# A two-layer attention and feed-forward kernel: one unrolled order of functions, gates in rows and six batches, head rsqrt on VectorE, 101 unread products

**Profile.** One profiled execution on the slowest core, in us unless ns is written; L12 is line 12 of the kernel. 1 busy time (PEld: TensorE's weight loads), 2 busy tenths in 40 slices (PEclk: granted clock), 3 DMA queues, 4 the chain that ended last, 5 costly groups with the idle time before them and its releaser, 6 DMA issues.

```text
span 526.1 us, 14975 instructions
## 1 busy us (share of the span) xinstructions
PE 404.0 (77%) x4694; PEld 329.2 (63%) x4726; DVE 380.6 (72%) x1641; ACT 296.4 (56%) x791; POOL 291.0 (55%) x377
## 2 busy tenths in 40 slices
PE   2566857596988889796969696979797979775655
PEld 1455736384767767685858585858685857653633
DVE  1656475878797988888888888888879797756330
ACT  3231416365675758575757575757575765675530
POOL 5505262647474747475757667575756575853221
PEclk9995658676696969696969697978788787789776
DMA  3201020100102020202020110102010101001000
GB/s 95 61 1 40 3 60 1 35 28 10 34 22 62 22 62 20 60 20 60 20 60 20 42 37 28 52 20 60 20 41 22 42 2 41 18 26 40 22 20 20
DMA packets 36588, 17.76 MB, mean 34 GB/s; under 512 B 2908, under 2 KB 36547, under 8 KB 36547
## 3 DMA queue, kind: packets, MB, share of 16 engines
q1 hardware_dynamic: 36546, 17.25, 11.5%
HBM read 13.05 MB, written 4.19 MB: 33 GB/s over the span
## 4 chain that ended last, share of the span: by engine, by line
PE 61%; DVE 17%; issue 14%; ACT 2%; POOL 2%; SPq 1%; DMA 1%; POOLq 0%; DVEq 0%; ACTq 0%
PE banks L1441 4%; PE banks L1451 4%; PE banks L1263 3%; PE banks L1483 3%; PE banks L1350 3%; DVE part_tmp L1135 3%; DVE part_tmp L1147 3%; PE banks L1337 3%; PE banks L1359 3%; PE banks L1297 3%; PE banks L1304 3%; PE banks L1289 3%; PE banks L1266 3%; PE banks L1345 2%; PE banks L1360 2%
## 5 line engine op out<-in xcount | busy, mean ns | idle before, releaser
L1399 PE MATMUL banks<-q_t,ctx_t 32*64 32x64 f32 x512 | 21.1, 267 | 37.7 <-DVE max_log L1140 37.7
L731 ACT ACTIVATE prob<-scm,neg_max 128x64 f32<-128x64 f32 x64 | 17.0, 336 | 47.9 <-DVE neg_max L1166 47.9
L1399 PEld LDWEIGHTS banks<-q_t,ctx_t 32*64 32x64 f32 x512 | 18.6, 171 | 40.2 <-issue 40.2
L503 POOL TENSOR_TENSOR h_rstd<-h_var,half_power 128x8 f32<-128x8 f32 x16 | 30.0, 1875 | 24.6 <-DVE h_var L971 24.6
L560 POOL TENSOR_TENSOR pg<-prob,gauss 128x256 f32<-128x256 f32 x16 | 11.6, 727 | 50.2 <-DVE prob L1199 50.2
L1263 PE MATMUL banks<-row_cols,parts 128*128 128x512 bf16 x32 | 20.3, 633 | 24.4 <-DVE parts L1154 23.4
L445 POOL TENSOR_TENSOR var_eps_c<-mv_c,eps_col 128x4 f32<-128x4 f32 x16 | 3.2, 203 | 58.8 <-DVE mv_c L847 58.8
L1226 DVE SCALAR_TENSOR_TENSOR weights<-banks,decay 128x512 f32<-128x512 f32 x16 | 11.1, 692 | 28.9 <-PE banks L1441 15.3
L1266 PEld LDWEIGHTS banks<-parts,pick_row 128*128 128x128 bf16 x256 | 19.8, 136 | 17.7 <-issue 17.7
L1359 PE MATMUL banks<-w_mix,x_now 128*128 128x128 f32 x128 | 28.2, 305 | 1.6 <-ACT k_relu L671 1.6
L507 POOL TENSOR_TENSOR h_rstd<-h_var,half_power 128x8 f32<-128x8 f32 x16 | 27.4, 1714 | 0.0
(11 more groups left out here) (226 smaller groups left out, 1461.6 us busy)
## 6 DMA issues: line engine op xcount, KB each, us to landing
x_all<-in_x_dram SPq DMA_DIRECT2D x16, 256.0 KB, 2.7
ctx_a<-in_ctx_dram SPq DMA_DIRECT2D x16, 256.0 KB, 2.7
ctx_c<-in_ctx_dram SPq DMA_DIRECT2D x16, 256.0 KB, 2.7
out_dram<-x_all SPq DMA_DIRECT2D x16, 256.0 KB, 2.4
w_raw<-in_L_ffn_weight_fp_dram SPq DMA_DIRECT2D x1, 64.0 KB
w_raw<-in_L_xattn_W_a_dram SPq DMA_DIRECT2D x1, 64.0 KB
w_raw<-in_L_ffn_W_r_dram SPq DMA_DIRECT2D x1, 64.0 KB
w_raw<-in_L_ffn_W_k_dram SPq DMA_DIRECT2D x1, 64.0 KB
```

Source lines behind the costliest of these rows:

```text
L503: pool.tensor_tensor(h_rstd[:, 0:8], h_var[:, 0:8], half_power[:, 0:8], ALU.pow).then_inc(h_rstd_ready, 1)
L1399: last = pe.matmul(score_ps[h % 2][half, h // 2, j, :], ctx_t[head, tokens], q_t[head, tokens], start=True, stop=True)
```

**Timings so far.**

| | before |
|---|---|
| median of 3 runs | 536.86 us (530.93 to 543.58) |
| profiled execution | span 526.1 us, 14975 instructions (no other time is given for it) |
| PE busy | 404.0 us (77%) |
| PE weight load busy | 329.2 us (63%) |
| DVE busy | 380.6 us (72%) |
| ACT busy | 296.4 us (56%) |
| POOL busy | 291.0 us (55%) |
| chain that ended last | PE 61%, DVE 17%, issue 14%, ACT 2%, POOL 2% |

**Task.**

```python
x = x + L0_xattn(layernorm(x), ctx, ctx, ...)   # A: stabilized mLSTM attention
x = x + L0_ffn(layernorm(x), ...)               # B: fp8-rounded linear layer
x = x + L1_xattn(ctx, layernorm(x), ...)        # C: attention in a predicted window
x = x + L1_ffn(layernorm(x), ...)               # D: receptance, squared relu, token shift

# A, per batch and head (NH = 4 heads of DH = 32)
ig, fg = gate_in @ igate_kernel + igate_bias, gate_in @ fgate_kernel + fgate_bias
cs = cumsum(log_sigmoid(fg))                     # along the sequence
log_D = where(causal, cs[t] - cs[s], -inf) + ig[s]
max_log_D = max(log_D, axis=-1)
C = (q @ k.T / sqrt(DH)) * exp(log_D - max_log_D)
hs = (C / (maximum(abs(sum(C)), exp(-max_log_D)) + 1e-6)) @ v
out = (hs - mean(hs)) * rsqrt(var(hs) + 1e-6) * outnorm_scale   # per head
```

**Patch.** Every operation becomes a function of its group, and each engine calls them in one fixed order per step, all steps written out (27 on TensorE, 29 on VectorE), over skews 0 to 13. All loads come first on SyncE, and the context stays in SBUF. The first eight groups enter two per step. The gates are copied out as columns by ScalarE, put into rows by eight small transfers per group, and the chain (log-sigmoid, running sum, maximum, split) runs for 1, 2, 3, 4, 4 and 2 groups at once, 32 partitions for each; three more transfers per group take the parts to TensorE. The head's reciprocal root is a seed and two polynomial steps on VectorE. The clamp and the rounding constant of stage B move from VectorE to GpSimd and ScalarE. The division by the window's softmax sum moves into the addition of stage C. 101 products whose result nothing reads are put into early steps of TensorE. Cut to its core:

```diff
+    FRONT = [0, 0, 1, 1, 2, 2, 3, 3, 4, 5, 6, 7, 8, 9, 10, 11]
+    CHAIN = [0, 1, 2, 5, 9, 11]
+    CHAIN_GROUPS = [[0], [1, 2], [3, 4, 5], [6, 7, 8, 9], [10, 11, 12, 13], [14, 15]]
+    SPARE = {
+        "ctx_transposes": {1: (7, 11), 3: (7, 4), 5: (7, 2), 7: (7, 5)},
+        "decay_1": {0: (7, 10), 1: (7, 12), 5: (7, 4)},
+        "gate_products": {8: (7, 2), 9: (7, 2)},
+        "gates_transpose": {2: (7, 2), 3: (7, 2), 4: (7, 2), 5: (7, 2), 6: (7, 3), 10: (7, 2)},
+        "key_weights": {1: (7, 4), 3: (7, 2), 5: (7, 2), 7: (7, 2)},
+        "q_transposes": {1: (7, 5), 3: (7, 2), 5: (7, 2), 7: (7, 2)},
+        "transpose_weights": {0: (1, 15)},
+    }
```

On SyncE:

```diff
+            def spread_gates(g):
+
+                c, quad = CHAIN_OF[g], QUAD_OF[g].start
+                sp.wait_ge(gate_cols_ready, g + 1)
...
+                for k in range(2):
+                    for j in range(TPG):
+                        sp.dma_start(gate_rows[c % 2][quad + 8 * j:quad + 8 * j + 8, k, :],
+                                     gate_cols[g % 2][32 * j + NH * k:32 * j + NH * k + NH, :]).then_inc(gate_rows_loaded[g % SLOTS], 16)
+
+            def spread_parts(g):
+
+                sp.wait_ge(spread_ready, CHAIN_OF[g] + 1)
...
+                for n in range(3):
+                    sp.dma_start(group_parts[g % SLOTS][32 * n:32 * n + 32, :, :], parts[CHAIN_OF[g] % 2][QUAD_OF[g], n, 0:5, :])\
+                        .then_inc(parts_loaded[g % SLOTS], 16)
...
+                if works(i, 68):
+                    store(i - 68)
...
+                if works(i, 34):
+                    spread_parts(i - 34)
+                for g in fronts(i, 33):
+                    spread_gates(g)
...
+                for g in fronts(i, 0):
+                    load(g)
```

On GpSimd:

```diff
-                    pool.tensor_tensor(h_rstd[:, 0:8], h_var[:, 0:8], half_power[:, 0:8], ALU.pow).then_inc(h_rstd_ready, 1)
...
-                    pool.tensor_tensor(off[:, :, :], iota_half_group, pos_fl[:, :].unsqueeze(2).to_broadcast([P, TPG, S]), ALU.subtract)\
...
+                pool.tensor_scalar(clipped[:, :], normed[B_][:, :, :].rearrange("p j d -> p (j d)"), FP8_MAX, -FP8_MAX, ALU.min, ALU.max)\
+                    .then_inc(clipped_ready, 1)
...
+                pool.tensor_scalar(magic[:, :], b_abs_x[:, :], FP8_MAX * ROUND_E4M3, 1.5 * E4M3_MIN_NORMAL * ROUND_E4M3, ALU.min, ALU.max)\
+                    .then_inc(magic_ready, 1)
```

On ScalarE:

```diff
-                    act.copy(kw_c[:, :], kw_all[:, g, :]).then_inc(kw_c_ready, 1)
...
+                act.activation(gate_cols[g % 2][:, :], gates_ps, ACT.Identity, bias=gate_bias[:, 0:1]).then_inc(gate_cols_ready, 1)
...
+                act.activation(abs_sum[:, :].rearrange("p (k c) -> p k c", k=2), sums, ACT.Abs).then_inc(abs_sum_ready, 1)
...
+                act.activation(b_abs_x[:, :], normed[B_][:, :, :].rearrange("p j d -> p (j d)"), ACT.Abs, scale=ROUND_E4M3).then_inc(b_abs_ready, 1)
```

On VectorE, five functions (`chain_abs`, `chain_z`, `chain_log`, `chain_max`, `chain_split`) replace the gate work of each group; of them, of the root and of the softmax sum:

```diff
-                    dve.tensor_copy(part_tmp[64:128, 0, :, :], rest[64:128, :, :]).then_inc(part0_ready, 1)
...
-                    dve.tensor_copy(part_tmp[96:128, 1, :, :], rest[96:128, :, :]).then_inc(part1_ready, 1)
...
-                    dve.tensor_copy(parts[:, :, :], rest[:, :, :]).then_inc(parts_ready, 1)
...
+            def chain_split(c):
+
+                rows = ROWS_OF[c]
...
+                dve.tensor_copy(parts[c % 2][rows, 0, 4:6, :], a_and_max[rows, :, :]).then_inc(part_ready, 1)
...
+                dve.tensor_tensor(parts[c % 2][rows, :, 0:TPG, :], parts[c % 2][rows, :, 5, :].unsqueeze(2).to_broadcast([n, 3, TPG, S]),
+                                  tile_mask[rows, :].unsqueeze(1).unsqueeze(3).to_broadcast([n, 3, TPG, S]), ALU.mult).then_inc(spread_ready, 1)
...
+                dve.tensor_scalar(h_seed[:, :].bitcast(I32), h_var[:, :].bitcast(I32), -0.5, RSQRT_SEED, ALU.mult, ALU.add)\
+                    .then_inc(newton_step, 1)
...
+                dve.scalar_tensor_tensor(out=h_rstd[:, :], in0=h_slope[:, :], scalar=1.5, in1=h_near[:, :], op0=ALU.add, op1=ALU.mult)\
+                    .then_inc(newton_step, 1)
...
-                    dve.tensor_tensor(att[:, :, :], pg[:, :, :], rden[:, :].unsqueeze(2).to_broadcast([P, TPG, S]), ALU.mult)\
...
+                for j in range(TPG):
+                    dve.scalar_tensor_tensor(out=x_all[:, g, j, :], in0=bank[5][:, P * j:P * j + P], scalar=rden[:, j:j + 1],
+                                             in1=x_all[:, g, j, :], op0=ALU.mult, op1=ALU.add).then_inc(stage_c_done, 1)
```

On TensorE:

```diff
-                    pe.matmul(rows_ps[:, 0, :], forget_exp, cum[:, :], start=True, stop=True)
...
-                        pe.matmul(gates_ps[:, j, :], q_t[:, P * j:P * j + P], gate_w_q[:, :], start=True, stop=False)
-                        last = pe.matmul(gates_ps[:, j, :], ctx_t[:, P * j:P * j + P], gate_w_c[:, :], start=False, stop=True)
...
+                for j in range(TPG):
+                    pe.matmul(gates_ps[32 * j:32 * j + 32, :], gate_w_q[:, :], q_t[g % RING][:, P * j:P * j + P], start=True, stop=False)
...
-                pe.matmul(bank[2 + k], parts[:, 0:2, :], row_cols[:, k, :, :, :], start=False, stop=False)
-                for u in range(2):
-                    for j in range(TPG):
-                        last = pe.matmul(decay_ps[k][:, u, j, :], pick_row[:, NH * j + 2 * u + k, :, :],
-                                         parts[:, 2, :], start=False, stop=(u == 1 and j == TPG - 1))
...
+                for b, half in enumerate(HALVES):
+                    pe.matmul(bank[2 + k][half, :], group[:, 4, :], row_cols[:, k, b, :, :, :], start=False, stop=False)
+                for u in range(2):
+                    last = pe.matmul(decay_ps[k][:, u, :, :], pick_row[:, 2 * u + k, :, :], group[:, 0:TPG, :], start=False, stop=u == 1)
...
+            def spare_products(block, g):
+
+                if g in SPARE[block]:
+                    b, count = SPARE[block][g]
+                    wait_read_out(b)
+                    for _ in range(count):
+                        pe.matmul(bank[b], ident_bf[:, :], ident_bf[:, :].unsqueeze(1).to_broadcast([P, TPG, P]), start=True, stop=True)
```

More of the change, by code:

```diff
@@ L137, in xattn_ffn_two_layers @@
[L137 to L141, removed]
[L142 to L146 removed]
+        ctx_all = sb("ctx_all", [P, NG, TPG, D])
@@ L294, in earlier, with fronts, chains @@
             return x.rearrange("p (n s) -> p n s", s=S)[:, :, 0:S - 1]
-        NSMALL = 10
+        NSMALL = 6
         def started(g):
-            return not (isinstance(g, int) and g <= 0)
+            return g > 0
         def first(g):
[L303 to L312, removed]
+            return g == 0
+        def fronts(i, skew):
+            return [g for g in range(NG) if FRONT[g] == i - skew]
+        def chains(i, skew):
+            return [c for c in range(len(CHAIN)) if CHAIN[c] == i - skew]
         def works(i, skew):
-            return not isinstance(i, int) or 0 <= i - skew < NG
+            return 0 <= i - skew < NG
         block = stack.enter_context(nc.Block())
@@ L431, in make_constants, with make_causal @@
+            def make_causal():
+                then(pool.memset(causal[:, :, :, :], 0.0))
+                then(pool.memset(back[0:32, :, :, :], 0.0))
                 for b, half in enumerate(HALVES):
@@ L567, in step @@
[L567 to L573 removed]
+                    b_clamp(i - 5)
+                if works(i, 4):
+                    a_add(i - 4)
+                if i == 1:
+                    make_causal()
@@ new lines, in step @@
+                if works(i, 5):
+                    b_magic(i - 5)
+                if works(i, 13):
+                    d_add(i - 13)
+                if works(i, 5):
+                    b_shifted(i - 5)
+                if works(i, 10):
+                    d_rstd(i - 10)
+                if works(i, 6):
+                    c_rstd(i - 6)
+                for g in fronts(i, 0):
+                    a_rstd(g)
+                if works(i, 4):
+                    b_rstd(i - 4)
+                if works(i, 8):
+                    c_weigh(i - 8)
@@ L778, in _ @@
-            steps(act, step)
+                if works(i, 2):
+                    decay_exp_0(i - 2)
+                if works(i, 4):
+                    b_abs(i - 4)
+                if works(i, 8):
+                    att_copy(i - 8)
+                if works(i, 10):
+                    d_copies(i - 10)
+                if works(i, 7):
+                    c_outside(i - 7)
+                if works(i, 6):
+                    c_copy(i - 6)
+                if works(i, 7):
+                    c_gauss(i - 7)
@@ new lines, in step @@
+                for g in fronts(i, 0):
+                    a_norm(g)
+                if works(i, 2):
+                    head_sums(i - 2)
+                if works(i, 2):
+                    head_squares(i - 2)
+                if works(i, 10):
+                    k_relu_copy(i - 10)
+                for g in fronts(i, 1):
+                    kw_copy(g)
```

(176 more changed lines are left out.)

1913 lines of the change are left out of this document (890 added, 1023 removed).

**Predicted.** TensorE was to bound the steps: 16 of 19 us (304 us), plus 45 us ahead of the first decay product and 58 us of drain, about 407 us of span. With runs some 2% above, it predicted 415 us, between 375 and 475.

**Outcome.**

| | before | after |
|---|---|---|
| median | 533.89 us (529.49 to 543.58, 4 runs) | 465.23 us (460.43 to 466.19, 4 runs) |
| profiled execution: time, span | not listed, 526.1 us | 464.31 us, 462.6 us |
| PE busy | 404.0 us (77%) | 375.4 us (81%) |
| DVE busy | 380.6 us (72%) | 303.5 us (66%) |
| ACT busy | 296.4 us (56%) | 287.6 us (62%) |

The account below looks back on a forecast made before the run.

Parts of the forecast that it names:

- the steady period before: In the kernel before, a group of four tiles was said to finish every 24.0 us, with TensorE and VectorE busy about 20.4 us.
- VectorE falls to 13 to 14 us a group: VectorE per group: fewer chain passes, moved clamps and one product less, minus eight Newton steps, leave about 13 to 14 us.
- a batch costs 7 us: Gate chain on VectorE: one pass for several groups was estimated at some 7 us, so 2.6 us a group.
- TensorE then bounds a step: Steady steps after the change: TensorE was to be the limit at 18.5 to 19 us a group, its waits gone.
- 45 us ahead of the first decay product: Start of the kernel: 45 us were estimated before the first decay product.
- gate transfers issued behind all loads: Start of the kernel: the reason given for the 45 us ahead of the first decay product.
- nine draining steps: End of the kernel: nine steps of about 6.5 us each were estimated, 58 us.
- the 101 unread products: Early TensorE steps: they were to fall mostly into idle time, where the granted clock was 0.57.
- what GpSimd loses with the root: GpSimd per group: loses the power, 1.9 us for half and nearly as much for the other; gains two passes of about 1.2 us.
- 2% from span to run: Whole kernel: the runs were said to lie some 2% above the span of about 407 us.
- The rival in which all 27 steps last 20.5 us or more: All steps: two transfer hops per group and eleven steps of skew give about 555 us; chance of slower 0.05.

**Why the prediction held, and where a step of it missed.**

The main cause of the gain is that the gate chain (log-sigmoid, running maximum, split into bf16 parts) runs six times on VectorE in place of sixteen, off the path of the scores. With 15 batches (passes of the chain) in place of six, each still a step ahead of its use, the changed kernel took 549.3 us, against 465.2 us with six and 533.9 us for the kernel before. In that kernel with 15 the steps were 25 to 28 us from the sixth on; its last step, the only late one without a batch, was 16.1 us. A batch costs VectorE the same for one group as for four: its 22 small operations add up to 10.6 us on 32 partitions and 10.8 us on 128, and its split takes 5.7 and 5.8 us. The Trainium skill, page "VectorE: DVE Perf Modes", section "The TRN2 errata — SBUF-src ops pay a fixed extra latency per instruction", gives (N+151)/0.96 ns for a float32 addition of two tensors, with N elements per partition and no term for the number of partitions; for N = 64 that is an estimate of 224 ns. The trace agrees: the chain's two-input operations of 64 elements mostly took 0.21 us on 32 partitions and 0.22 to 0.23 us on 128.

About half of the gain can also be had by TensorE's clock alone. The kernel before, with nothing changed but 11 unread products per group placed into its two waits for the chain, took 496.7 us: the granted clock of a step rose from 0.81 to 1.00 and the step fell from 27.3 to 24.3 us. A mean of 0.81 between full clock and half (2.4 and 1.2 GHz) means the lower level for some 10 us of every 27.3 us. In the step of the kernel before from 249.5 us the clock is 1.00 up to 265 us; TensorE then waits 1.8 and 2.0 us for the chain, is busy 1.3 us of 4 us, and from 269 to 273 us the clock is 0.50. The Trainium skill, page "TensorE: Matmul & The Clock Gate", section "HAM oscillation — how this bites in real kernels", tells of waits for a DMA that return in every tile and let the engine fall back to the lower clock each time; the steady steps here show the same with a wait for VectorE. At 24.3 us VectorE was busy 23.2 us, which leaves little room without fewer operations on it. The two causes overlap, since the chain's waits come just before the fall of the clock; no run tells how a changed kernel would do at a fixed clock.

Point by point:

- The prediction read the steady period before as 24.0 us, from the first group's last addition to the sixteenth's. It is 27.3 us: the later of those additions lie in the drain, whose steps are shorter. TensorE and VectorE held 23.2 us each in a step, not 20.4.
- It said that VectorE falls to 13 to 14 us a group and a batch costs 7 us. Over the fifteen steps VectorE was busy 14.7 us a step, batches included, so the sum came out nearly right; but an undisturbed step, which holds no batch at all, has 13.6 us already, and a batch of four takes 10.8 us, not 7 (23.8 us busy in a 25.0 us step).
- It said that TensorE then bounds a step at 18.5 to 19 us. The average step was 19.3 us, but mostly of two kinds: seven steps of 14.0 to 16.0 us, none of which holds a batch, the last of them at full clock with TensorE busy 15.9 of 16.0 us; and six of 22.6 to 28.8 us, five with a batch and one behind one, where VectorE was the busier in the step looked at (23.8 us, TensorE 18.3 us, of 25.0 us). The mean was right by luck: its errors offset one another.
- It put 45 us ahead of the first decay product, which started at 52.0 us; the first product of the weighted sum followed at 57.1 us (36.1 us before). The mechanism it named, gate transfers issued behind all loads, holds: the first gates were ready in columns at 24.7 us, but their transfers went out from 33.4 us, after the last load, and VectorE waited 13.0 us for them.
- It estimated nine draining steps at 6.5 us, 58 us, without saying what work such a step holds. This is the step of the prediction that failed most: from value product to value product the drain's steps were 10.7 to 13.7 us, but for the last of 7.3 us. In the second and third of them (10.9 and 10.7 us, full clock) ScalarE was busy 10.3 and 9.9 us, with normalizations and copies out of PSUM above all, and TensorE 10.3 and 9.3 us; which of the two sets them is not shown, as no run took work off either. From the fifth on (11.8 to 13.7 us) ScalarE was busy 5.6 us at most, and the granted clock fell to 0.78, 0.79 and 0.50: there the products of stage D wait in turn for VectorE and ScalarE (2.5, 0.7 and 0.8 us within one step), and the eight value products of a step took 2.07 us in place of 1.16 us. With stage D's receptance product in a PSUM bank of its own the last steps got shorter (9.4 and 2.8 us in place of 13.7 and 7.3 us) and the kernel took 456.6 us, but the middle steps stayed at 10.6 us.
- It expected the 101 unread products (products whose result nothing reads) to fall mostly into idle time early, and gave them no gain. Without them the kernel took 473.3 us, 8 us more: they cost less than they brought, and early key-weight products ran at full clock more often.
- It counted what GpSimd loses with the root (1.9 us for half a group) and gains, but let TensorE alone bound the step. With the root put back there the kernel took 473.0 us, 8 us more, and two late steps were 17.7 us in place of 16.0.
- It added 2% from span to run, 8 us. The profiled run was 464.3 us with a span of 462.6 us, 1.7 us more.

The sum was 407 us: 45 us to the first decay product, sixteen steps of 19 us (304 us) and 58 us of drain. Up to the first decay product, from there to the last group's (fifteen steps), and on to the end (a step and the drain) that is 45, 285 and 77 us; measured were 52.0, 289.6 and 121.0 us, so 44 of the 56 us that the span was longer lie behind the last group's decay. 465.2 us lies inside the range of 375 to 475 us, 50 us above the predicted 415: the width of the range took in the missed drain. The rival in which all 27 steps last 20.5 us or more and the kernel is slower did not come true.

**What to carry to other kernels.**

A chain of many small operations costs VectorE by their number: put several groups side by side on the partitions, and it is paid once. Take a steady period from one step to the next in the steady stretch, never from the first to the last event of a pipelined kernel, and when the pipeline gets deeper, count each engine's work in a draining step before giving it a time. Before rebuilding around a wait, fill it with unread products: that is a small edit, and here it showed that about half of the loss could be had back through the clock.

**What the hardware showed that I had not expected.**

- Small VectorE operations stretch beside GpSimd: the second subtraction of the split took 0.28 us early (32 x 128), where GpSimd stood idle, and 1.27 us in a full step (128 x 128; 1.26 us for 32 x 128 in the kernel with 15 batches), the length of GpSimd's own operation beside it; the cast before it took 0.21 and 0.96 us. GpSimd in the changed kernel (timeline), while VectorE split a batch of four groups from 223.8 to 229.6 us:

```profile
224.50 1.10 POOL L534 TENSOR_TENSOR v_aug<-ctx_all,v_mean 128x512 f32<-128x512 f32 x1
225.56 1.27 POOL L546 TENSOR_TENSOR h_s<-h_n,head_scale 128x512 f32<-128x512 f32 x1
226.93 0.61 POOL L560 TENSOR_SCALAR clipped<-normed_b 128x512 f32<-128x512 f32 x1
227.51 1.26 POOL L553 TENSOR_TENSOR x_all<-x_all,h_s 128x512 f32<-128x512 f32 x1
228.86 1.21 POOL L568 TENSOR_SCALAR magic<-b_abs_x 128x512 f32<-128x512 f32 x1
```

  The Trainium skill, page "SBUF — State Buffer", section "Who interferes with whom", says that VectorE operations with two inputs in SBUF, and casts in a two-port mode, share a pair of ports with GpSimd that one holds for a whole operation; the times in these rows agree, though they do not show the mode of a cast. So the 22 operations of a batch, 5.9 us of VectorE at the start (between 40.0 and 46.9 us), take 10.8 us in a full step.
- The clock column of a profile can read full at the start where the clock was not. Without the unread products it read 1.00 from 40 to 130 us, while the key-weight pairs there took 2.07 us, the time of the lower level; I take it to read full until the first change that it has on record. The duration of a known product is the safer reading at the start of a kernel.
